# Whole-tile attention products, sample variances batched with the slots, first-convolution groups moved to other units

## The chip, the cores and the metric

One core of a Trainium2 chip runs the program. The metric is the device time of one execution in microseconds. PE is TensorE, DVE is VectorE, ACT is ScalarE, POOL is GpSimd, and SP is SyncE, which here only issues DMAs.

## What is computed

```python
h = x[:, None, :]                                  # 64 samples of 20000
for w, g, b, s in zip(conv_ws, ln_gs, ln_bs, strides):   # 7 convolutions to 128 channels
    h = _conv1d(h, w, s)
    h = jax.nn.gelu(layernorm_over_channels(h) * g + b, approximate=False)
h = layernorm(h) * fln_g + fln_b;  h = h @ proj_w + proj_b     # 62 tokens of 192 per sample
h = h + linear_attention(layernorm(h))             # q (k^T v) per head, no softmax
h = h + mixture_of_experts(layernorm(h))           # 4 + 4 experts, with capacity
```

Convolution 0 has one input channel and stride 5, the others go from 128 to 128 channels. The attention has 192 channels (12 heads of 16), so its weights are cut into a chunk of 128 rows and one of 64.

## The kernel before

Samples go in 32 pairs. Everything runs out of on-chip memory, and one loop body handles one pair. In it eleven *units* (`UNITS`) make 18 *slots* (`SLOTS`, numbers k = 0 to 17). A unit of layers 1 to 3 makes two slots of 500 columns by five steps: `odd`, `mid`, `even`, `second`, `square`. A unit of layers 4 to 7 is one step, `single`. Units 0 to 10 are, by their slots: 0 and 1; 2 and 3; 4 and 5; 6; 7; 8 and 9; 10 and 11; 12 and 13; 14 and 15; 16; 17. The layers overlap between pairs: layer 7 of a body belongs to an earlier pair.

Each slot passes through: products on PE (line 1314), sum with a shared product on DVE (`add_shared`, L941), square on ACT (L708), `colsum` on PE (L1378, the variance by a ones vector, four 128x32 tiles side by side, into bank ps_v), the inverse square root for a batch of six slots on DVE (`statistics`, written `newton`, in three pieces: four, four and five instructions, L900 to L914), `bcast` on PE (L1388, spreads the factors over 128 partitions, into the one bank ps_r), `normalise` on DVE (L954) and Gelu on ACT (`finish`, L718). `bcast` of slot k comes LAG = 8 slots after its products. DVE also makes two differences per unit (L933) that the products `even` and `second` need.

Convolution 0 of the next pair: `zmm` (L1271) and `products` (L831) give the summands of each position's variance; `psum` (L1278) sums them into ps_w with the *data* as stationary operand; `rsqrt` (L813 to L825) works on a 125x64 block and, in its last instruction, spreads the result to 125x1024; `pbc` (L1286) transposes that to sample layout; `samples` (L835, written `xnorm`) multiplies. Then four groups `l0` of four 32x128 tiles (L1303) write the banks ps_c, ps_a and ps_w, and ACT evicts each with Gelu (`l0_gelu`, L686).

Attention of a pair is nine steps `att` 0 to 8 between PE and DVE or ACT: through bank ps_a, steps 4 to 8 in the next body. Their second chunk uses 64 rows (`[0:CB]`) or 64 columns.

The order is written out by hand: `EXTRA` says, for each unit, after which step (`first`, `early`, `half`, `even`, `mid`, `late`, `last`) an extra step stands, `L0_AFTER` after which units the groups of convolution 0 stand. All engines follow this one order (`order`), each taking its own steps, in program order; semaphores tie them together.

After the loop `finish_order` ends the last pairs (four attention passes more), and then comes the mixture of experts, some 500 us. The change doesn't touch that.

Of the kernel before, what the change touches and what calls it, by code (L numbers as in the profile page):

```python
# [26 lines left out]
BLK = Q // 2  # L27
QUAD = 32
# [36 lines left out]
def slots_of(unit):  # L65
# [16 lines left out]

BATCH = 6
PARTS = 3
NB = NS // BATCH

# [5 lines left out]
L0_AFTER = {5: 0, 6: 1, 7: 2, 8: 3}  # L92
PREP = ("zmm", "prod", "psum", "rsqrt", "pbc", "xnorm")
# [3 lines left out]
EXTRA = {0: {"first": "z", "early": "c-2 c-1 n-0 n-1", "mid": "a4"},  # L97
# [10 lines left out]

KINDS = {"z": "zmm", "y": "prod", "s": "psum", "q": "rsqrt", "b": "pbc", "w": "xnorm", "a": "att", "x": "ln",
# [3 lines left out]
def tile_of(n):  # L113

    g, q = n // GROUPS, n % GROUPS
    return (n + 1) % RES0, g // 2, 2 * q + g % 2, q


def order(first, with_next):
# [3 lines left out]
    def extra(u, where):  # L123
        for word in EXTRA[u].get(where, "").split():
            what, arg = KINDS[word[0]], word[1:]
            before = arg[0:1] == "-" or what in ("att", "ln") and int(arg) >= LATE_ATT
            if before and first or what in PREP and not with_next:
                continue
            if what == "newton":
                out.append((what, (-1 if before else int(arg[0]), int(arg[1]))))  # L130
            else:
                out.append((what, int(arg or 0)))

    def bcast(k):
        if k >= 0 or not first:
            out.append(("bcast", k))

    evictions = []
    for u, unit in enumerate(UNITS):
        k = UNIT_AT.index(u)  # L140
        extra(u, "first")
        if unit[0] <= PAIRED:
# [10 lines left out]
            evictions = []  # L153
            if u in L0_AFTER and with_next:
                out.append(("l0", L0_AFTER[u]))
                evictions = [("l0_gelu", n) for n in range(GROUPS * L0_AFTER[u], GROUPS * (L0_AFTER[u] + 1))]
# [3 lines left out]
        else:  # L160
# [3 lines left out]
            evictions = []  # L164
        extra(u, "last")
    return out
# [58 lines left out]
def batch_of(k):  # L225

    if k < NS:
        return k // BATCH, k % BATCH, BATCH
    at = NS
    for step, units in enumerate(LAST):  # L230
        n = sum(len(slots_of(unit)) for unit in units)
        if k < at + n:
            return NB + step, k - at, n
        at += n


# [27 lines left out]
def audio_tower(nc, xt, w0, wc, aff, projw, projb, wqkv, bq, bkv, wproj, bproj, wr, br, w1, b1, w2, b2,  # L264
                ident, center, ones, onesc, gmask, rmask, mmask, amask, valid, bmask, tri, iota, ids, select, partm,
                xs_dram, yc_dram, yu_dram, out):
    with ExitStack() as ctx:
# [6 lines left out]
        def sem(name):  # L274
# [22 lines left out]
        rmask_sb = sb("rmask_sb", [XR, HALF])  # L297
# [18 lines left out]
        views = {"wcv": (P, NTAP, C), "wmid": (P, PAIRED, C), "center_sb": (P, P), "w0c": (P, HALF, PITCH), "w0t": (XR, P),  # L316
                 "w0r": (XR, 2, P), "projw_sb": (P, C2), "projb_sb": (P, C2), "wqkv_sb": (P, 2, 3 * C2),
                 "bkv_sb": (P, 2 * C2), "wproj_sb": (P, 2, C2), "bproj_sb": (P, C2), "vv": (P, BLK), "y0": (P, BLK), "na": (P, BLK), "nb": (P, BLK), "c2": (P, BLK), "d2": (P, BLK),
                 "rstd": (P, BLK), "rest": (P, BLK),
                 "nt": (P, 4, 4 * 2 * HALF), "hb": (P, C2), "hp": (P, C2), "xn": (P, 2 * P),  # L320
                 "xnT": (P, 2, P), "qT": (P, 2, P), "kv": (P, 2 * C2), "km": (P, 2, C2), "ms": (P, 2, C2),
                 "oT": (P, 2, P), "x2T": (P, 2, P)}
        size_of = {name: int(np.prod(shape[1:])) for name, shape in views.items()}
        n_work = (6 + YCOPIES + 5) * N + 4 * 2 * XR
# [17 lines left out]
        wcv, center_sb, w0c, w0t, w0r = view("wcv"), view("center_sb"), view("w0c"), view("w0t"), view("w0r")  # L342
        projw_sb, projb_sb, wqkv_sb, bkv_sb = view("projw_sb"), view("projb_sb"), view("wqkv_sb"), view("bkv_sb")
        wproj_sb, bproj_sb, nt = view("wproj_sb"), view("bproj_sb"), view("nt")
# [6 lines left out]
        km, ms, oT, x2T = view("km"), view("ms"), view("oT"), view("x2T")  # L351
# [66 lines left out]
        prstd_ready = sem("prstd_ready")  # L418
# [64 lines left out]
        zrow = sb("zrow", [P, C2])  # L483
# [8 lines left out]
        NEWTON = 9  # L492
        N_WLOADS = 32
# [22 lines left out]
        def _(sp):  # L516
            for dst, src in [(id_sb[:], ident), (mean_sb[:], onesc), (gmask_sb[:], gmask), (rmask_sb[:], rmask),
# [3 lines left out]
                             (select_col[:], select), (partm_sb[:], partm), (wcv[:, 0:TAP0[7], :], wc), (wcv[:, TAP0[7], :], ident),  # L521
# [29 lines left out]
            for c in range(0, TILES, 2):  # L551
                sp.dma_start(xs_dram[c * P:(c + 2) * P, :].rearrange("(a p) n -> p a n", p=P),
                             zrow[:].unsqueeze(1).to_broadcast([P, 2, C2])).then_inc(cleared, 16)
# [57 lines left out]
        def _(pool_e):  # L611
# [9 lines left out]
            nc.gpsimd.memset(zrow[:], 0.0).then_inc(inited, 1)  # L621
# [42 lines left out]
        def _(act):  # L664
# [57 lines left out]
            def body(i, first=False, with_next=True):  # L722
                for what, k in order(first, with_next):
# [6 lines left out]
                    elif what == "l0_gelu":  # L730
                        l0_tile(i + 1, k)
# [38 lines left out]
        def _(dve):  # L770
# [8 lines left out]

            dve.wait_ge(inited, 1)  # L780
# [22 lines left out]
            def rsqrt(i, piece):  # L803
                n = [3 * piece]

                def then(ins):
                    n[0] += 1
                    ins.then_inc(newton, 1)
                    dve.wait_ge(newton, i * NEWTON + n[0])
                v, y, a, c, d = pv[0:BLK, :], nt[0:BLK, 0, :], nt[0:BLK, 1, :], nt[0:BLK, 2, :], nt[0:BLK, 3, :]  # L810
                if piece == 0:
                    dve.wait_ge(psum_ready, i + 1)
                    then(nc.vector.tensor_scalar(v, ps_w[0:BLK, 0, 0:4 * 2 * HALF], EPS, EPS, ALU.add, ALU.max))  # L813
                    then(nc.vector.tensor_scalar(y.bitcast(I32), v.bitcast(I32), -0.5, float(0x5F3759DF), ALU.mult, ALU.add))
                    then(nc.vector.tensor_tensor(a, y, y, ALU.mult))
                elif piece == 1:
                    then(nc.vector.tensor_tensor(c, a, v, ALU.mult))
                    then(nc.vector.tensor_scalar(d, c, 0.375, -1.25, ALU.mult, ALU.add))
                    then(nc.vector.tensor_tensor(a, d, c, ALU.mult))
                else:  # L820
                    then(nc.vector.scalar_tensor_tensor(d, a, 1.875, y, ALU.add, ALU.mult))
                    then(nc.vector.scalar_tensor_tensor(a, d, -0.5, d, ALU.mult, ALU.mult))
                    then(nc.vector.tensor_tensor(c, a, v, ALU.mult))
                    wide_c = [BLK, 4 * 2 * HALF, PITCH]
                    nc.vector.scalar_tensor_tensor(prx[0:BLK].rearrange("p (m k) -> p m k", k=PITCH),  # L825
                                                   c.unsqueeze(2).to_broadcast(wide_c), 1.5,
                                                   d.unsqueeze(2).to_broadcast(wide_c), ALU.add, ALU.mult).then_inc(prstd_ready, 1)

# [4 lines left out]
            def samples(i):  # L833
                dve.wait_ge(pbc_ready, i + 1)
                nc.vector.tensor_tensor(xnorm, ps_w[0:XR, 0:2, 0:N], xin, ALU.mult).then_inc(xn_ready, 1)  # L835
# [52 lines left out]
            def statistics(i, batch, piece):  # L888

                Bn = i * NB + batch  # L890
                n = [4 * piece]

                def then(ins):
                    n[0] += 1
                    ins.then_inc(stat_seq, 1)
                    dve.wait_ge(stat_seq, Bn * STEPS + n[0])
                b = batch % NB
                if piece == 0:
                    dve.wait_ge(summed, i * NS + batch_end(batch))
                    then(ts(vv, ps_v[:, 0:BLK], EPS, None, ALU.add))  # L900
                    then(ts(y0.bitcast(I32), vv.bitcast(I32), -0.5, float(0x5F3759DF), ALU.mult, ALU.add))
                    then(tt(na, y0, y0, ALU.mult))
                    then(tt(nb, na, vv, ALU.mult))
                elif piece == 1:
                    then(stt(na, nb, -10.0 / 3.0, nb, ALU.add, ALU.mult))
                    then(stt(d2, na, 5.0, y0, ALU.add, ALU.mult))
                    then(stt(na, d2, -0.5 * 0.375 ** 3, d2, ALU.mult, ALU.mult))
                    then(tt(c2, na, vv, ALU.mult))
                else:
                    stt(high[:], c2, 1.5 * 0.375, d2, ALU.add, ALU.mult)  # L910
                    then(stt(rstd, c2, 1.5 * 0.375, d2, ALU.add, ALU.mult))
                    stt(second[:], high[:], partm_sb[:, 0:1], rstd, ALU.mult, ALU.add)
                    then(stt(rest, high[:], partm_sb[:, 0:1], rstd, ALU.mult, ALU.add))
# [730 lines left out]
```

## Time and profile before

| | us |
|---|---|
| median of 3 runs | 2813.31 (2807.32 to 2814.78) |
| profiled execution, time | 2818.0 |
| its span, first to last instruction | 2816.1 |
| PE busy, share of the span | 2492.4 (89%) |
| DVE, ACT busy | 1835.7 (65%), 1412.2 (50%) |

The profile shares the span among engines. `x16` on a PE row counts passes: an f32 product is two passes. A recorded duration reaches past the start of the next product, because matmuls are pipelined. What an operation takes from PE is the distance from its start to the start of what follows.

### The profile page before, as it was taken

To read this page: it belongs to the slowest core of one execution; us is meant where nothing else is said; L and a number is where in the kernel's file an instruction comes from. 1 tells how busy PE (TensorE), PEld (TensorE's weight loads), DVE (VectorE), ACT (ScalarE), POOL (GpSimd) and SP (SyncE) were. 2 spreads that over 40 slices of the span, in tenths; PEclk is the share of its full clock that TensorE was granted. 3 is DMA by queue.
4 is the path that set the end of the run, shared out by engine and by line. 5 is a ranking of instruction groups with operands and counts; after the bars stand their busy time and mean duration, and the time that the engine had idled before them with its cause. 6 is when DMAs were issued, how large, how long until landed. Compare 5 with 4: busy or idle time off the path is not lost.

```text
span 2816.1 us, 55216 instructions
## 1 busy us (share of the span) xinstructions
PE 2492.4 (89%) x16042; PEld 1412.7 (50%) x16043; DVE 1835.7 (65%) x4689; ACT 1412.2 (50%) x2437; POOL 180.3 (6%) x214
## 2 busy tenths in 40 slices
PE   3999999999999999999999999999999761899960
PEld 1444444444444444444444444444444331889960
DVE  2677777777777777777777777777777445553341
ACT  1556565666666656565555565656564310223320
POOL 2000000000000000000000000000000003022322
PEclk9999999999999999999999999999999655999985
DMA  4000000000000000000000000000000005112212
GB/s 135 6 5 5 5 5 5 7 6 5 5 5 5 5 5 5 5 5 5 5 5 5 5 7 5 5 5 5 5 0 1 1 1 184 40 62 69 74 47 68
DMA packets 59445, 57.64 MB, mean 20 GB/s; under 512 B 12520, under 2 KB 55368, under 8 KB 59280
## 3 DMA queue, kind: packets, MB, share of 16 engines
q1 hardware_dynamic: 53264, 44.59, 5.5%
q0 software_dynamic: 6144, 12.59, 1.6%
q8 instruction: 20, 0.33, 0.1%
q14 instruction: 17, 0.14, 0.0%
HBM read 35.61 MB, written 21.53 MB: 20 GB/s over the span
## 4 chain that ended last, share of the span: by engine, by line
PE 69%; DVE 16%; issue 8%; ACT 2%; SPq 1%; POOL 1%; DMA 1%; DVEq 1%; ACTq 0%; POOLq 0%
PE ps_y L1314 24%; PE ps_c L1314 7%; PE ps_c L1303 5%; PE ps_r L1388 5%; DVE pool L933 3%; PE ps_v L1378 3%; PE ps_r L1533 2%; PE ps_w L1271 2%; PE ps_c L1533 2%; DVE pool L954 2%; PE ps_w L1278 2%; PE ps_y L1523 2%; PE ps_w L1523 2%; PE ps_y L1524 2%; PE ps_w L1524 2%
## 5 line engine op out<-in xcount | busy, mean ns | idle before, releaser
L1314 PE MATMUL ps_y<-pool 128*128 128x500 f32 x1816 | 914.5, 606 | 11.8 <-DVE pool L933 9.4
L708 ACT ACTIVATE pool<-pool 128x500 f32<-128x500 f32 (+2 forms) x592 | 337.5, 570 | 392.7 <-DVE pool L941 388.2
L954 DVE TENSOR_TENSOR pool<-pool,ps_r 128x500 f32<-128x500 f32 (+2 forms) x592 | 360.6, 609 | 260.5 <-PE ps_r L1388 249.4
L718 ACT ACTIVATE pool<-pool,aff_sb 128x500 f32<-128x500 f32 (+2 forms) x557 | 424.2, 767 | 181.1 <-DVE pool L954 174.7
L941 DVE TENSOR_TENSOR pool<-ps_y,pool 128x500 f32<-128x500 f32 x454 | 307.1, 676 | 213.4 <-PE ps_y L1314 177.2
L1314 PEld LDWEIGHTS ps_y<-pool 128*128 128x128 f32 x1816 | 300.3, 190 | 257.1 <-issue 138.5
L1314 PE MATMUL ps_c<-pool 128*128 128x500 f32 (+2 forms) x1004 | 418.5, 522 | 3.9 <-ACT pool L702 1.3
L933 DVE TENSOR_TENSOR pool<-pool 128x500 f32<-128x500 f32 x454 | 286.5, 672 | 21.2 <-ACT pool L686 19.7
L1388 PEld LDWEIGHTS ps_r<-parts,select_sb 128*128 128x128 bf16 x2368 | 149.0, 100 | 283.1 <-issue 233.2
L1388 PE MATMUL ps_r<-parts,select_sb 128*128 128x125 bf16 (+2 forms) x2368 | 222.3, 216 | 63.5 <-DVE parts L914 33.3
L1314 PEld LDWEIGHTS ps_c<-pool 128*128 128x128 f32 x1004 | 174.5, 197 | 155.1 <-issue 103.8
L1378 PEld LDWEIGHTS ps_v<-pool,mean_sb 128*32 128x32 f32 x4736 | 102.7, 109 | 207.3 <-issue 125.9
L693 ACT ACTIVATE pool<-ps_c 128x500 f32<-128x500 f32 x227 | 131.8, 580 | 143.6 <-PE ps_c L1314 139.7
L1378 PE MATMUL ps_v<-pool,mean_sb 128*32 128x125 f32 (+2 forms) x4736 | 189.4, 267 | 4.5 <-ACT pool L708 4.5
L625 POOL TENSOR_TENSOR trs<-tv,mhalf 128x1 f32<-128x1 f32 x72 | 39.6, 549 | 2275.6 <-DVE tv L842 2275.6
L686 ACT ACTIVATE pool<-ps_w,aff_sb 128x500 f32<-128x500 f32 x256 | 182.6, 770 | 0.0
L686 ACT ACTIVATE pool<-ps_c,aff_sb 128x500 f32<-128x500 f32 x128 | 98.3, 768 | 155.7 <-PE ps_w L1303 155.7
L1303 PE MATMUL ps_c<-pool 32*128 32x500 f32 x256 | 144.5, 645 | 10.9 <-ACT pool L686 8.6
L1303 PE MATMUL ps_w<-pool 32*128 32x500 f32 x512 | 145.4, 645 | 0.0
L1303 PE MATMUL ps_a<-pool 32*128 32x500 f32 x256 | 144.6, 645 | 0.0
L762 ACT ACTIVATE pool<-ps_w 128x512 f32<-128x512 f32 (+1 forms) x62 | 30.5, 491 | 149.6 <-PE ps_w L1524 147.0
L686 ACT ACTIVATE pool<-ps_a,aff_sb 128x500 f32<-128x500 f32 x128 | 97.6, 762 | 0.0
(232 smaller groups left out, 3280.1 us busy)
## 6 DMA issues: line engine op xcount, KB each, us to landing
pool<-in_xt SPq DMA_DIRECT2D x480, 19.5 KB
xs_dram<-zrow SPq DMA_DIRECT2D x31, 192.0 KB, 2.9
pool<-xs_dram SPq DMA_DIRECT2D x62, 96.0 KB
pool<-in_w SPq DMA_DIRECT2D x8, 576.0 KB
yc_dram<-pool SPq DMA_DIRECT2D x34, 96.0 KB
pool<-in_w SPq DMA_DIRECT2D x8, 384.0 KB
out_dram<-h SPq DMA_DIRECT2D x16, 186.0 KB
yu_dram<-pool SPq DMA_DIRECT2D x28, 96.0 KB
```

What stands on the lines that cost most here:

```text
L686: nc.scalar.activation(act0[:, r, :, 0:Q], act_in, ACT.Gelu, bias=aff_sb[:, 1, 0:1], scale=aff_sb[:, 0, 0:1]).then_inc(l0_gelu, 1)
L693: nc.scalar.activation(shared, ps_c[:, 0:N], ACT.Identity).then_inc(c_done, 1)
L708: nc.scalar.activation(sq[:, k % 2, 0:n], ycp[:, k % YCOPIES, 0:n], ACT.Square).then_inc(sq_done, 1)
L718: nc.scalar.activation(dst, src, ACT.Identity if layer == 7 else ACT.Gelu, bias=aff_sb[:, 1, layer:layer + 1], scale=aff_sb[:, 0, layer:la ...
L933: nc.vector.tensor_tensor(wide(diff[:, at_d, a, :]), tile(layer, 2 * t + 4 * a), tile(layer, 2 * t + 2), ALU.subtract).then_inc(diff_ready, 1)
L941: nc.vector.tensor_tensor(ycp[:, k % YCOPIES, :], ps_y[:, 0 if first else 1, 0:N], shared, ALU.add).then_inc(added, 1)
L954: nc.vector.tensor_tensor(nrm[:, k % 2, 0:n], ycp[:, k % YCOPIES, 0:n], ps_r[:, 0:n], ALU.mult).then_inc(norm_done, 1)
L1303: last = mm(l0_banks[q][:, 0:N], w0r[rows, j % 2, :], xnorm[rows, h, :], start=True, stop=True)
L1314: return mm(wide(bank), w, rows, start=start, stop=stop)
L1378: last = mm(ps_v[QUAD * j:QUAD * (j + 1), 0:w], mean_sb[:, hot:hot + QUAD], sq[:, k % 2, j * w:(j + 1) * w], start=(row == 0), stop=(row = ...
L1388: last = mm(ps_r[:, j * w:(j + 1) * w], select_sb[:, j * BATCH + row, :], parts[:, batch % NB, 0:w], start=True, stop=True)
L1523: mm(at_f, w1_cur[k][:, 0, f * P:(f + 1) * P], xt_ch[k][:, 0, :], start=True, stop=False)
```

## The change

1. Attention: every product uses all 128 rows and 128 columns. The padding rows of the weights, `qT`, `oT` and the tails of `km` and `ms` are cleared once at the start.
2. Sample variances: `psum` now has the constant `rmask` (128x32) as stationary operand and the data as moving operand, and adds into ps_v, beside the slots' sums, in the four-tile form of `colsum`. The batches are shifted by two slots (`FIRST = 2`), and batch 0 (slots 2 to 7) carries the samples in rows 15 on. Its `statistics` are 156 columns wide instead of 125 (slot 7 stands in columns 125 on). `rsqrt` is gone (nine instructions and the spreading one). `pbc` takes its factors from `rstd` by a constant `spread`: eight products as before, but 64x128, two row halves writing two banks. One more constant is loaded (128x512).
3. Convolution 0: its groups stand after units 6, 7, 8 and, for the fourth, after unit 0 of the next body (before: 5, 6, 7, 8). The tile order changes with it. `EXTRA` is rewritten.

The steps of one body from unit 5 on, and unit 3 to 4, before and after (`n` is newton, `c` colsum, `g` an eviction of convolution 0):

```
before, units 3, 4: bcast-2 c4 c5 n0.0 single6 n0.1 pbc bcast-1 ln6 n0.2 single7
after,  units 3, 4: bcast-2 single6 ln6 att7 bcast-1 single7 c5
before, units 5, 6: odd8 c6 att7 mid8 xnorm even8 c7 bcast0 second8 l0.0 g0 g1 square9 bcast1
    odd10 mid10 att8 g2 g3 even10 c8 c9 bcast2 att0 second10 l0.1 g4 g5 square11 bcast3
after,  units 5, 6: c6 odd8 c7 n0.0 n0.1 mid8 even8 bcast0 second8 att8 square9 bcast1
    odd10 mid10 c8 c9 n0.2 even10 att0 pbc xnorm bcast2 second10 l0.0 g0 g1 square11 bcast3
before, unit 8 on: odd14 mid14 n1.2 g10 g11 even14 c12 c13 bcast6 att1 second14 l0.3 g12 g13
    square15 bcast7 bcast8 c14 att2 c15 g14 g15 single16 bcast9 att3 single17
after,  unit 8 on: odd14 mid14 att1 g6 g7 even14 bcast6 c13 n1.0 n1.1 second14 n1.2 l0.2 g8 g9
    square15 bcast7 att2 bcast8 g10 g11 single16 att3 c14 c15 bcast9 single17
```

```diff
+FIRST = 2
+BESIDE = AT[6, 0]
+SAMPLES_IN = (BESIDE - FIRST) // BATCH
-L0_AFTER = {5: 0, 6: 1, 7: 2, 8: 3}
+L0_ORDER = [1, 2, 3, 4, 5, 6, 7, 8, 0, 9, 10, 11, 12, 13, 14, 15]
+L0_AFTER = {6: 0, 7: 1, 8: 2, 0: 3}
+AHEAD = 3
...
+def columns_of(k):
+    _, row, _ = batch_of(k)
+    n = SPREAD.get(slot_of(k)[0], N) // 4
+    if k < NS and k % NS == BESIDE:
+        return row - 1, slice(BLK, BLK + n)
+    return row, slice(0, n)
...
                 elif what == "psum":
+                    first = isinstance(i, int) and i == 0
                     pe.wait_ge(prod_done, i + 1)
-                    for j in range(4):
-                        for h in range(2):
-                            c0 = (j * 2 + h) * HALF
-                            last = mm(ps_w[0:BLK, 0, c0:c0 + HALF], prod[:, h, j * BLK:(j + 1) * BLK], rmask_sb[:],
-                                      start=True, stop=True)
+                    for h in range(2):
+                        for j in range(4):
+                            last = mm(ps_v[QUAD * j:QUAD * (j + 1), 0:BLK], rmask_sb[:, HALF * (1 - h):HALF * (1 - h) + QUAD],
+                                      prod[:, h, j * BLK:(j + 1) * BLK], start=(first and h == 0), stop=(first and h == 1))
...
-                    pe.wait_ge(prstd_ready, i + 1)
+                    if isinstance(i, int) and i == 0:
+                        pe.wait_ge(newton, 9)
+                    else:
+                        pe.wait_ge(stat_seq, ((i - 1) * NB + SAMPLES_IN + 2) * STEPS)
                     for h in range(2):
-                        for j in range(4):
-                            m = 2 * j + h
-                            last = mm(ps_w[0:XR, h, j * BLK:(j + 1) * BLK], prx[0:BLK, m * XR:(m + 1) * XR],
-                                      id_sb[0:BLK, 0:BLK], start=True, stop=True)
+                        for j in range(2):
+                            for a in range(2):
+                                c0 = (2 * h + j) * BLK
+                                last = mm(ps_w[0:XR, a, c0:c0 + BLK], spread[64 * a:64 * (a + 1), 2 * h + j, :],
+                                          rstd[64 * a:64 * (a + 1), 0:BLK], start=True, stop=True)
...
                 elif k == 2:
-                    for c, w in ((0, P), (1, CB)):
-                        mm(ps_a[0:w, c * P:(c + 1) * P], wqkv_sb[:, 0, c * P:c * P + w], xnT[:, 0, :], start=True, stop=False)
-                        last = mm(ps_a[0:w, c * P:(c + 1) * P], wqkv_sb[0:CB, 1, c * P:c * P + w], xnT[0:CB, 1, :],
-                                  start=False, stop=True)
+                    for c in range(2):
+                        cols = slice(c * P, (c + 1) * P)
+                        mm(ps_a[:, cols], wqkv_sb[:, 0, cols], xnT[:, 0, :], start=True, stop=False)
+                        last = mm(ps_a[:, cols], wqkv_sb[:, 1, cols], xnT[:, 1, :], start=False, stop=True)
...
-                    last = mm(ps_a[:, 0:2 * C2], xnT[0:CB, 1, :], wqkv_sb[0:CB, 1, C2:3 * C2], start=False, stop=True)
+                    last = mm(ps_a[:, 0:2 * C2], xnT[:, 1, :], wqkv_sb[:, 1, C2:3 * C2], start=False, stop=True)
```

## Rows read from the trace of the kernel before

**Rows 1.** Stretches: us; busy PE, PEld, DVE, ACT, POOL; clock, DMA. Pair, finish.

```profile
989.40:1054.70 65.30, 63.15 (x409) 31.48 (x409) 48.29 (x118) 39.82 (x69) 1.10 (x2) 1.00 0.02 5
2130.00:2300.00 170.00, 131.70 (x707) 70.94 (x705) 89.48 (x259) 56.70 (x112) 4.39 (x8) 0.73 0.00 1
```

**Rows 2.** Waits of PE in that pair: us in total, times, longest.

```profile
PE ps_r L1388 <- DVE parts L914: 0.8, 2, 0.4
PE ps_r L1388 <- DVE pool L954: 0.7, 2, 0.5
```

**Rows 3.** Timeline of PE, start and duration in us: attention steps 5 and 6.

```profile
1003.77 0.39 PE L1418 MATMUL ps_a<-pool 128*128 128x64 f32 x2
...
1004.96 1.94 PE L1314 MATMUL ps_y<-pool 128*128 128x500 f32 x4
...
1006.96 0.55 PE L1422 MATMUL ps_a<-pool 128*128 128x192 f32 x2
1007.44 0.59 PE L1423 MATMUL ps_a<-pool 64*128 64x192 f32 x2
```

**Rows 4.** Timeline of PE: attention steps 2, 3 and 4 with what follows each.

```profile
1044.90 0.49 PE L1404 MATMUL ps_a<-pool 128*128 128x128 f32 x2
1045.32 0.49 PE L1405 MATMUL ps_a<-pool 64*128 64x128 f32 x2
1045.74 0.43 PE L1404 MATMUL ps_a<-pool 128*64 128x128 f32 x2
1046.10 0.43 PE L1405 MATMUL ps_a<-pool 64*64 64x128 f32 x2
1046.46 0.42 PE L1378 MATMUL ps_v<-pool,mean_sb 128*32 128x125 f32 x8
...
1048.02 0.86 PE L1408 MATMUL ps_a<-pool 128*128 128x384 f32 x2
...
1049.65 0.48 PE L1314 MATMUL ps_c<-pool 128*128 128x124 f32 x2
...
1054.90 0.44 PE L1412 MATMUL ps_a<-pool 128*128 128x128 f32 x2
...
1056.20 1.11 PE L1314 MATMUL ps_y<-pool 128*128 128x500 f32 x2
```

**Rows 5.** Timeline of PE: psum, 500-column products, two colsums, pbc, with what follows.

```profile
998.42 1.81 PE L1278 MATMUL ps_w<-rmask_sb,pool 128*125 128x8 f32 x16
1000.09 0.38 PE L1388 MATMUL ps_r<-parts,select_sb 128*128 128x125 bf16 x4
...
1001.20 1.00 PE L1314 MATMUL ps_c<-pool 128*128 128x500 f32 x2
1002.04 1.00 PE L1314 MATMUL ps_y<-pool 128*128 128x500 f32 x2
1002.97 0.63 PE L1378 MATMUL ps_v<-pool,mean_sb 128*32 128x125 f32 x16
...
1011.78 1.95 PE L1286 MATMUL ps_w<-id_sb,pool 125*128 125x125 f32 x16
1013.56 0.26 PE L1388 MATMUL ps_r<-parts,select_sb 128*128 128x31 bf16 x4
```

**Rows 6.** Timeline of PE: one bank of a group of convolution 0, both passes.

```profile
1034.53 0.68 PE L1303 MATMUL ps_c<-pool 32*128 32x500 f32 x1
...
1035.05 0.58 PE L1303 MATMUL ps_c<-pool 32*128 32x500 f32 x1
```

**Rows 7.** Groups by line, whole span: busy us, mean ns of one, idle us before.

```profile
L954 DVE TENSOR_TENSOR pool<-pool,ps_r 128x500 f32<-128x500 f32 (+2 forms) x592 | 360.6, 609 | 260.5 <-PE ps_r L1388 249.4
L941 DVE TENSOR_TENSOR pool<-ps_y,pool 128x500 f32<-128x500 f32 x454 | 307.1, 676 | 213.4 <-PE ps_y L1314 177.2
...
L686 ACT ACTIVATE pool<-ps_w,aff_sb 128x500 f32<-128x500 f32 x256 | 182.6, 770 | 0.0
...
L906 DVE SCALAR_TENSOR_TENSOR pool<-pool 128x125 f32<-128x125 f32 x102 | 29.6, 290 | 3.5
```

More of the change, by code:

```diff
@@ L27 @@
 BLK = Q // 2
+WIDE = BLK + 31
 QUAD = 32
@@ L91 @@
 GROUPS = 4
-L0_AFTER = {5: 0, 6: 1, 7: 2, 8: 3}
-PREP = ("zmm", "prod", "psum", "rsqrt", "pbc", "xnorm")
-EXTRA = {0: {"first": "z", "early": "c-2 c-1 n-0 n-1", "mid": "a4"},
[10 rows of a table removed]
-KINDS = {"z": "zmm", "y": "prod", "s": "psum", "q": "rsqrt", "b": "pbc", "w": "xnorm", "a": "att", "x": "ln",
+L0_ORDER = [1, 2, 3, 4, 5, 6, 7, 8, 0, 9, 10, 11, 12, 13, 14, 15]
+L0_AFTER = {6: 0, 7: 1, 8: 2, 0: 3}
+AHEAD = 3
+PREP = ("zmm", "prod", "psum", "pbc", "xnorm")
+EXTRA = {0: {"early": "a4", "late": "c-2 c-1"},
+         1: {"even": "c0 c1", "mid": "n-0"},
+         2: {"first": "z n-1 a5", "early": "n-2", "half": "c2 y", "last": "c3 s c4 a6"},
+         3: {"late": "x6", "last": "a7"},
+         4: {"last": "c5"},
+         5: {"first": "c6", "early": "c7 n00 n01", "late": "a8"},
+         6: {"half": "c8 c9 n02", "even": "a0 b w"},
+         7: {"late": "c10", "last": "x0 c11 c12"},
+         8: {"half": "a1", "mid": "c13 n10 n11", "late": "n12", "last": "a2"},
+         9: {"late": "a3 c14", "last": "c15"},
+         10: {}}
+KINDS = {"z": "zmm", "y": "prod", "s": "psum", "b": "pbc", "w": "xnorm", "a": "att", "x": "ln",
          "n": "newton", "c": "colsum"}
@@ L125, in extra @@
             what, arg = KINDS[word[0]], word[1:]
-            before = arg[0:1] == "-" or what in ("att", "ln") and int(arg) >= LATE_ATT
+            before = what == "colsum" and arg[0:1] == "-" or what in ("att", "ln") and int(arg) >= LATE_ATT
             if before and first or what in PREP and not with_next:
@@ L129, in extra @@
             if what == "newton":
-                out.append((what, (-1 if before else int(arg[0]), int(arg[1]))))
+                out.append((what, (-1 if arg[0] == "-" else int(arg[0]), int(arg[1]))))
             else:
@@ L136, in bcast, with l0_here @@
             out.append(("bcast", k))
+    def l0_here(u):
+        g = L0_AFTER.get(u, -1)
+        if g < 0 or g < AHEAD and not with_next or g >= AHEAD and first:
+            return []
+        out.append(("l0", g))
+        return [("l0_gelu", n) for n in range(GROUPS * g, GROUPS * (g + 1))]
     evictions = []
@@ L152, in order @@
             extra(u, "late")
[L153 to L156, printed above, removed]
+            evictions = l0_here(u)
             out += evictions[:2] + [("square", k + 1)]
@@ L163, in order @@
             out += evictions + [("single", k)]
-            evictions = []
+            extra(u, "late")
+            evictions = l0_here(u)
         extra(u, "last")
-    return out
+    return out + evictions
 def unit_steps(k):
@@ L888, in statistics @@
             def statistics(i, batch, piece):
-                Bn = i * NB + batch
+                Bn = i * NB + batch + 1
                 n = [4 * piece]
+                alone = isinstance(i, int) and i == -1
+                prepared = PAIRS if isinstance(i, int) and i == PAIRS - 1 else i + 2
+                count, base = (newton, 0) if alone else (stat_seq, Bn * STEPS)
+                w = WIDE if batch == SAMPLES_IN and not alone else BLK
                 def then(ins):
                     n[0] += 1
-                    ins.then_inc(stat_seq, 1)
-                    dve.wait_ge(stat_seq, Bn * STEPS + n[0])
+                    ins.then_inc(count, 1)
+                    dve.wait_ge(count, base + n[0])
@@ L904, in statistics @@
                 elif piece == 1:
[L905 to L908, printed above, removed]
-                else:
[L910 to L913, printed above, removed]
-                    last = stt(parts[:, b, :], second[:], partm_sb[:, 1:2], rest, ALU.mult, ALU.add)
+                    then(stt(at(na), at(nb), -10.0 / 3.0, at(nb), ALU.add, ALU.mult))
@@ new lines, in statistics @@
+                    then(stt(at(d2), at(na), 5.0, at(y0), ALU.add, ALU.mult))
+                    then(stt(at(na), at(d2), -0.5 * 0.375 ** 3, at(d2), ALU.mult, ALU.mult))
+                    then(tt(at(c2), at(na), at(vv), ALU.mult))
+                else:
+                    if batch == SAMPLES_IN + 1:
+                        dve.wait_ge(pbc_ready, prepared)
+                    stt(at(high), at(c2), 1.5 * 0.375, at(d2), ALU.add, ALU.mult)
+                    then(stt(at(rstd), at(c2), 1.5 * 0.375, at(d2), ALU.add, ALU.mult))
+                    if alone:
+                        return
+                    stt(at(second), at(high), partm_sb[:, 0:1], at(rstd), ALU.mult, ALU.add)
+                    then(stt(at(rest), at(high), partm_sb[:, 0:1], at(rstd), ALU.mult, ALU.add))
+                    last = stt(parts[:, b, 0:w], at(second), partm_sb[:, 1:2], at(rest), ALU.mult, ALU.add)
@@ L1387, in bcast @@
                 for j in range(4):
-                    last = mm(ps_r[:, j * w:(j + 1) * w], select_sb[:, j * BATCH + row, :], parts[:, batch % NB, 0:w],
+                    last = mm(ps_r[:, j * w:(j + 1) * w], select_sb[:, j * BATCH + row, :], parts[:, batch % NB, cols],
                               start=True, stop=True)
@@ L1606, in _constants @@
         "select": select,
+        "spread_rows": np.concatenate([(p[:, None] % 64 - QUAD * j - SAMPLE_ROW == rows[None, :] + HALF * h).astype(f)
+                                       for h in range(2) for j in range(2)], axis=1),
         "partm": -np.stack([p % QUAD % PARTS >= 1, p % QUAD % PARTS >= 2], axis=1).astype(f),
```

164 lines of the change are left out of this document (80 added, 84 removed), and 10 rows, old and new, of the table EXTRA.

## The prediction

> **What bounds the kernel now.** I read first the page's busy shares, then the stretches, the waits of PE inside one pair, and last PE's own timeline. In the stretch of one pair, cut at the same step at both ends, PE is busy for 63.15 of 65.30 us at a granted clock of 1.00, DVE for 48.29 and ACT for 39.82 [rows 1]. So the loop, some 32 x 65.3 = 2090 of the 2816 us, is bound by what PE executes, and only 65.30 - 63.15 = 2.15 us of a pair are idle. The waits that the profile can name are few: two on the last instruction of a batch's statistics (L914, 0.8 together) and two on a normalise (L954, 0.7) [rows 2]. What takes a product away from PE is therefore worth its full distance to the next start, as long as the order doesn't open new waits. That is the whole question of this change: it lightens PE and writes the order anew.
>
> **Attention with whole tiles.** The distances tell what the split products cost. Step 2 begins at 1044.90 and colsum follows at 1046.46: 1.56 us for four products, each of 0.36 to 0.42, though they stream only 128 columns [rows 4]. For a 128x128 product of 125 columns in an unbroken row of whole tiles the measure is pbc: eight products (16 passes) from 1011.78 to 1013.56, 0.22 each; and psum, with 8 columns only, still takes 1.67 / 8 = 0.21 each, so 0.21 is also the floor for a narrow product with a full-width weight load [rows 5]. So:
> - step 2: 4 x 0.22 = 0.88 for 1.56, saves 0.68.
> - step 3: 1049.65 - 1048.02 = 1.63 for two products of 384 columns. A 500-column product takes 0.84, from 1001.20 to 1002.04 [rows 5], so 384 columns take 0.64 and two 1.28: saves 0.35.
> - step 4: 1056.20 - 1054.90 = 1.30, four at 0.22: saves 0.42 [rows 4].
> - step 5: 1004.96 - 1003.77 = 1.19, four at 0.22 (half of them have 64 columns and stand on the floor): saves 0.31.
> - step 6: L1422 starts at 1006.96, L1423 ends at 1008.03 [rows 3]; some 0.17 of that end is drain, as where a product's record ends after the next start, so 0.90 for two products of 192 columns; whole tiles take 2 x 0.32: saves 0.25. The router product, with 8 columns, I leave out.
>
> Together 2.0 us for a pair. The bounds: 0 if the split costs nothing and the distance is the weights' own; 2.4 if the edges to the neighbours shrink too.
>
> The row that carries this is that the split products run one after another: 1044.90, 1045.32, 1045.74, 1046.10 [rows 4]. The Trainium skill, TensorEngine Tiling (Array Packing), section "Key Properties", says that a change of the tiling mode drains TensorE; that agrees with the 0.14 to 0.20 us by which each split product exceeds 0.22. Its section "Theoretical Speedup" speaks against the change: products with a small dimension of at most 64 should run up to twice as fast when cut into tiles. By that, filling up to whole tiles gives nothing away only if the pieces never overlap; the four starts say that they don't.
>
> **Sample variances.** psum goes from 1.67 us [rows 5] to 16 passes in the four-tile form between two colsums. Two colsums are 16 passes and record 0.63 us with entry and drain [rows 5]; as the form is already entered, I take 0.5. Saves 1.17; the bounds are 1.0 and 1.3.
>
> pbc keeps its eight products, but as 64x128 halves. No 64-row pair side by side is in the trace. The nearest rows are the 32x128 tiles of convolution 0: four tiles together take 0.52 for a pass [rows 6], where 500 columns alone need 0.84 / 2 = 0.42, so row tiles do run side by side and so do their weight loads. Then pbc is eight rounds of 0.11 (a pass of pbc: 1.78 / 16 [rows 5]), 0.88, with an entry and an exit of the form of some 0.1 each, what a pass of a group takes above 0.42: 1.05, saves 0.73. If the halves don't overlap it is 1.78 + 0.2, a loss of 0.2. I take 0.73, since the group's tiles [rows 6] are of the same kind, and keep -0.2 and +0.9 as ends.
>
> On DVE the ten instructions L813 to L825 go; the thirteen of batch 0 grow from 125 to 156 columns, at most 13 x 0.29 x 31 / 125 = 0.9 us if all of their 0.29 [rows 7] scaled. This is off the path on average, since DVE has 17 us free in a pair [rows 1]. The cover is gone where DVE's work bunches, and the new order does bunch it.
>
> **The new order.** I walk the two queues through the places that changed.
>
> Unit 8. All thirteen vector steps of batch 1 now stand between c13 and bcast8. DVE after c13: n1.0 and n1.1 are 8 x 0.32 (0.29 and 0.03 of wait) = 2.6, the sum of second14 0.68, n1.2 five times 0.32, 1.6, normalise of bcast7 0.61, and it starts 0.7 late behind the normalise of bcast6: 6.2 us [rows 7]. PE after c13: second14 1.7, l0.2 1.05, two passes of 0.52 [rows 6], bcast7 0.22, step 2 0.88: 3.85. Besides, step 2 now follows bcast7 at once, and waits until ACT has evicted the second tile of l0.2 from ps_a: two Gelus of 0.77 [rows 7] after the group, less bcast7, 1.3 us. Before, bcast8 and c14 stood there. The two overlap in part; PE idles 2.0 to 2.4 here, and I take 2.0.
>
> Unit 6. pbc waits for n0.2. DVE after the differences of unit 6 (0.6 each, like a sum) has n0.2 with 1.7, while PE goes through even10 0.84 [rows 5] and step 0 (192 columns, 0.32 and an entry): some 0.3 idle at pbc. l0.0 then needs xnorm, which covers 1000 columns, twice a sum's 0.6, behind the sum of even10 and step 0's own DVE instructions: another 0.3, an estimate.
>
> Units 3 and 4. pbc stood between single6 and single7 and covered ACT's copy out of ps_c; now only step 7 and bcast-1 do. 0.4 idle at single7. Queued behind it on PE are c5, c6 and unit 5; nobody else waits.
>
> Units 0 to 2. The group l0.3 moves from unit 8 to unit 0, and its two late Gelus ahead of even2. ACT has 25 us free in a pair [rows 1]; PE doesn't wait. SP's loads of the next pair still go out after xnorm and are needed at zmm; both moved back by about two units. POOL has only its two powers for a pair, in the same order as before.
>
> That is 3.0, and with 0.1 for small ones 3.1 us idle in place of 2.15: a loss of 0.95 for each pair.
>
> **Sum.** Per pair 2.0 + 1.17 + 0.73 - 0.95 = 2.95. The preparation stands in 31 bodies: 31 x 2.95 = 91.5. The last body has only the attention, 2.0. The finish has four more passes; PE is busy 131.7 of its 170 us [rows 1], so I count 4 x 2.0 x 0.77 = 6.2. Ahead of the loop psum and pbc come once more, shorter by 1.9, against one more load and a few clears before the first product: zero, 2 either way. The experts are untouched. In all 99.7: 2818.0 - 99.7 = 2718.3 for the profiled execution. That lies 0.17% above the median of the runs shown, so 2718.3 x 2813.31 / 2818.0 = 2714 us.
>
> **Rivals.**
> - *The halves of pbc don't overlap.* 0.93 x 31 = 29 us less gain: 2743. Against it stands the group of convolution 0 [rows 6]; for it, that no 64-row pair is in the trace.
> - *The order opens no net idle.* DVE has ten instructions less in a pair and at most 0.9 us more in those that grow, and the idle stays at 2.15: 0.95 x 31 = 29 more: 2685.
> - *The pieces of attention overlapped already*, two sharing the array. Then whole tiles save nothing: 36 x 2.0 = 72 less, 2786. Against it stand the four starts one after another [rows 4]. It is the outcome that the section "Theoretical Speedup" of TensorEngine Tiling (Array Packing) in the Trainium skill would lead to.
> - *DVE becomes the bound, and the kernel is slower.* From c7 through units 5 and 6 DVE has n0 (13 steps widened, 4.7 us), four sums, four normalises and the second unit's differences (6.4), steps 0 and 8 and xnorm (some 2.7): 13.8 us against some 12 on PE, where four products of each unit make 2 x 3.4 and the small steps the rest. Every microsecond that DVE is late at c7 is then paid at l0.0, and that lateness is carried into unit 8, where it is paid at bcast8. PE has 2.95 us to give for a pair; from a lateness of 3 us on the gain is gone, and with 3.6 it is 0.65 x 31 = 20 us slower, 2834. Against it: before c7, units 3 and 4 give DVE a rest, since PE is in single6 for three products of 0.84 [rows 5].
>
> **How the numbers follow.** Forecast 0.56; pbc without overlap 0.14; no net idle 0.17; attention already overlapped 0.06; DVE bound 0.07. The likeliest is 2714. The first three hold 0.87; with their own spread (the bounds of pbc and of the idle, each some 0.3 us for a pair, 10 us) the range from 2672 to 2765 leaves out the last two and a little of the others, together 2 in 10. All but the last are faster by far more than 0.3% (8 us), about what a measurement of this kernel can tell from no change. The DVE case in a milder form would end near zero, so 0.91 faster, 0.02 within, 0.07 slower.
>
> **What would show it.** In a pair of the changed trace PE busy should be near 59.3 and the pair near 62.3. Step 2 should take 0.9 from start to start, psum 0.5, pbc 1.05. The longest waits of PE should be at step 2 on ACT's eviction and at bcast8 on DVE, about 2 us together, with small ones at pbc and single7. A pair of 64 or more with PE busy below 60 would mean that DVE sets the pace; PE busy above 61 that the tiles were mis-costed.

## The result and the profile after

The changed kernel takes 2692.36 us (2688.67 to 2697.31), the kernel before 2814.05 beside it (2807.32 to 2817.0): a ratio of 0.9572 [0.9549, 0.9595], 122 us less. The forecast was 2714, range 2672 to 2765. The profiled execution spans 2695.5 us where it was 2816.1.

The page's first part of the kernel after, busy time and share of the span:

```profile
PE 2350.1 (87%) x16042; PEld 1352.8 (50%) x16043; DVE 1760.4 (65%) x4398; ACT 1393.0 (52%) x2437; POOL 180.0 (7%) x215
```

PE has lost 142 us of work and DVE 75. For a whole pair I now cut from the start of attention step 0 to its next start. Two neighbouring pairs of before, columns as in [rows 1]:

```profile
1157.19:1224.51 67.32, 65.17 (x415) 32.85 (x413) 48.68 (x119) 40.05 (x70) 1.10 (x2) 0.97 0.02 5
1224.51:1290.25 65.74, 63.60 (x416) 31.92 (x413) 48.71 (x119) 39.83 (x70) 1.10 (x2) 1.00 0.02 5
```

and two of after:

```profile
1034.24:1096.68 62.44, 59.83 (x413) 30.20 (x412) 46.12 (x109) 39.28 (x69) 1.09 (x2) 1.00 0.02 5
1096.68:1160.31 63.63, 61.21 (x413) 31.29 (x412) 46.08 (x109) 39.28 (x69) 1.09 (x2) 0.97 0.02 5
```

At full clock a pair went from 65.74 to 62.44: PE's work fell by 3.77 and its idle time rose from 2.14 to 2.61. In either kernel 8 of 30 pairs are longer, by 1.6 before and 1.2 after: their row shows a clock of 0.97, as PE runs a stretch of a few us at 1.2 GHz.

Where the 120.6 us of the two spans lie: 30 pairs 102.8 (66.16 on average to 62.73), ahead of the first step 0 9.4, from step 0 of the last body but one to the last router product 9.9, the experts 1.5 the other way. Some 2.8 of the 9.4 are not saved but moved to the end by this cut: before, `pbc` (1.78) and the first group of convolution 0 (1.05) stand ahead of a body's step 0, after they stand behind it.

PE's waits in the first of the two pairs after (us, times, longest), which answer to [rows 2]:

```profile
PE ps_a L1441 <- ACT pool L718: 1.3, 1, 1.3
PE ps_c L1347 <- ACT pool L734: 0.5, 2, 0.3
PE ps_r L1424 <- DVE pool L984: 0.5, 2, 0.2
PE ps_w L1319 <- DVE parts L944: 0.2, 1, 0.2
```

PE's timeline after, the operations that answer to [rows 3 to 5], in us from the start:

```profile
1011.82 0.33 PE L1454 MATMUL ps_a<-pool 128*128 128x64 f32 x2
...
1012.66 1.06 PE L1347 MATMUL ps_y<-pool 128*128 128x500 f32 x2
...
1018.57 0.61 PE L1307 MATMUL ps_v<-pool,rmask_sb 128*32 128x125 f32 x16
1019.00 0.40 PE L1413 MATMUL ps_v<-pool,mean_sb 128*32 128x125 f32 x8
1019.33 0.59 PE L1458 MATMUL ps_a<-pool 128*128 128x192 f32 x2
1019.75 0.49 PE L1459 MATMUL ps_a<-pool 128*128 128x192 f32 x2
1020.08 0.28 PE L1424 MATMUL ps_r<-parts,select_sb 128*128 128x62 bf16 x4
...
1034.90 1.16 PE L1319 MATMUL ps_w<-pool 64*128 64x125 f32 x16 [0.17 <-DVE parts L944]
1035.99 0.39 PE L1424 MATMUL ps_r<-parts,select_sb 128*128 128x125 bf16 x4
...
1054.29 0.49 PE L1441 MATMUL ps_a<-pool 128*128 128x128 f32 x2 [1.35 <-ACT pool L718]
1054.62 0.39 PE L1442 MATMUL ps_a<-pool 128*128 128x128 f32 x2
1054.84 0.39 PE L1441 MATMUL ps_a<-pool 128*128 128x128 f32 x2
1055.06 0.39 PE L1442 MATMUL ps_a<-pool 128*128 128x128 f32 x2
1055.69 0.39 PE L1424 MATMUL ps_r<-parts,select_sb 128*128 128x125 bf16 x4 [0.24 <-DVE pool L984]
1055.92 1.10 PE L1347 MATMUL ps_c<-pool 128*128 128x248 f32 x4
1056.86 0.81 PE L1444 MATMUL ps_a<-pool 128*128 128x384 f32 x2
1057.50 0.81 PE L1445 MATMUL ps_a<-pool 128*128 128x384 f32 x2
1058.24 0.63 PE L1413 MATMUL ps_v<-pool,mean_sb 128*32 128x125 f32 x16
...
1060.87 0.38 PE L1448 MATMUL ps_a<-pool 128*128 128x128 f32 x2
...
1061.71 1.06 PE L1347 MATMUL ps_c<-pool 128*128 128x500 f32 x2
```

Start to start, forecast in brackets: step 5 0.84 (0.88), psum 0.43 (0.5), step 6 0.75 (0.64), pbc 1.09 (1.05), step 2 0.33 and then 0.22 a product (0.88 in all), step 3 1.38 (1.28), step 4 0.84 (0.88). Step 2 starts with the announced wait for ACT's eviction. Its last product starts at 1055.06, and `bcast8` behind it waits only 0.24 for DVE.

### The profile page after: what moved, and what is told of

The parts are those of the page before. It is cut to its first block, busy times and chain, and to the rows that moved or that the text cites. A ratio compares the mean times of both kernels' runs of the same rounds, so it can differ in the third digit from the quotient of the medians.

```text
span 2695.5 us, 54720 instructions
## 1 busy us (share of the span) xinstructions
PE 2350.1 (87%) x16042; PEld 1352.8 (50%) x16043; DVE 1760.4 (65%) x4398; ACT 1393.0 (52%) x2437; POOL 180.0 (7%) x215
## 4 chain that ended last, share of the span: by engine, by line
PE 68%; DVE 17%; issue 6%; POOL 2%; ACT 2%; DVEq 1%; SPq 1%; DMA 0%; POOLq 0%; ACTq 0%
PE ps_y L1347 21%; PE ps_c L1347 12%; PE ps_v L1413 5%; PE ps_r L1424 5%; PE ps_c L1336 4%; DVE pool L984 3%; PE ps_r L1571 2%; PE ps_w L1300 2%; PE ps_c L1571 2%; PE ps_y L1561 2%; PE ps_w L1561 2%; PE ps_y L1562 2%; PE ps_w L1562 2%; DVE pool L963 2%; PE ps_w L1319 1%
## 5 line engine op out<-in xcount | busy, mean ns | idle before, releaser
L794 ACT ACTIVATE pool<-ps_y 128x512 f32<-128x512 f32 (+1 forms) x62 | 30.4, 490 | 132.5 <-PE ps_y L1562 132.5
```

## Experiments

Each kernel was timed against the kernel before. The period is the distance from one step 0 to the next on PE's timeline, in the loop; "half clock" is the time, in us, that PE's granted clock stood at 1.2 GHz in 30 periods. The "undisturbed" period is the shortest that recurs; in a_dve8 every period has half clock in it.

| kernel | median us | ratio to before | mean period | undisturbed | idle in it (median) | half clock |
|---|---|---|---|---|---|---|
| before | 2814.05 | 1 | 66.16 | 65.74 | 2.15 | 27 |
| after | 2692.36 | 0.9572 [0.9549, 0.9595] | 62.73 | 62.44 | 2.61 | 27 |
| b_whole | 2736.38 | 0.974 [0.9706, 0.9774] | 64.02 | 64.00 | 2.36 | 0 |
| a_split | 2770.95 | 0.9861 [0.9827, 0.9895] | 64.67 | 63.28 | 1.95 | 116 |
| a_pbc_full | 2720.09 | 0.9676 [0.9643, 0.9709] | 63.45 | 63.23 | 2.61 | 21 |
| a_att2late | 2746.81 | 0.9775 [0.974, 0.981] | 64.31 | 63.53 | 3.57 | 85 |
| a_l0_9 | 2762.24 | 0.9821 [0.9804, 0.9838] | 64.83 | 64.75 | 4.42 | 10 |
| a_dve | 2835.01 | 1.0088 [1.0067, 1.011] | 67.13 | 65.9 | 5.67 | 82 |
| a_dve1 | 2756.62 | 0.9797 [0.9757, 0.9838] | 64.84 | 63.61 | 3.28 | 102 |
| a_dve8 | 2816.63 | 1.0008 [0.9992, 1.0024] | 66.58 | 66.09 | 4.82 | 154 |
| a_unit8 | 2668.43 | 0.9488 [0.9472, 0.9505] | 62.11 | 62.12 | 2.23 | 0 |
| a_best | 2666.27 | 0.9476 [0.9458, 0.9495] | 61.91 | 61.92 | 1.91 | 0 |

**Attention alone, put in (b_whole) and taken out (a_split).** b_whole is before with the attention block of the change, a_split the changed kernel with the old block. From the edit of b_whole, one product:

```diff
...
-                        last = mm(ps_a[0:w, c * P:(c + 1) * P], wqkv_sb[0:CB, 1, c * P:c * P + w], xnT[0:CB, 1, :],
-                                  start=False, stop=True)
...
+                        last = mm(ps_a[:, cols], wqkv_sb[:, 1, cols], xnT[:, 1, :], start=False, stop=True)
...
```

> The kernel before with whole-tile attention products alone; order, sample variances and convolution 0 stay as they were. Theory W (the split products take PE time one after another, and each form change costs): 36 passes x 2.0 us less, 2814 - 72 = 2742, the pair at 63.7, PE idle unchanged near 2.15 for a pair. Rival O (the pieces overlapped, the gain of the change comes from the order and from the work taken off DVE): within 10 us of 2814.

> The changed kernel with the attention products cut into 128 and 64 again, all else as changed. Theory W: 2692 + 36 x 2.0 = 2764; a little less, 2750 to 2764, if the longer step 2 lies in the shadow of the wait for bcast8. Rival O: 2692 to 2700.

b_whole takes 78 us from before, a_split gives 79 back to after. The rest of the change, variances and order together, is worth 44 (2736.38 - 2692.36); no run parts these two. One pair of b_whole at full clock:

```profile
1124.27:1188.27 64.00, 61.64 (x415) 31.88 (x413) 48.73 (x119) 39.52 (x70) 1.10 (x2) 1.00 0.02 5
```

PE's work is 1.96 less than in the 65.74 us pair of before. The half clock is gone as well, 0.4 a pair on average. In a_split a pair at full clock is only 0.84 longer than in after:

```profile
1254.83:1318.11 63.28, 61.24 (x414) 30.34 (x413) 46.17 (x109) 39.37 (x69) 1.10 (x2) 1.00 0.02 5
```

PE's work is 1.41 more there, but its idle time 0.57 less. Half clock makes the rest: the mean is 1.94 longer. So the total is about the same twice, but not the make-up.

**pbc with whole rows (a_pbc_full).** Its products take all 128 rows, so both halves of a factor block are summed and the sample factors are other numbers.

```diff
-                                last = mm(ps_w[0:XR, a, c0:c0 + BLK], spread[64 * a:64 * (a + 1), 2 * h + j, :],
-                                          rstd[64 * a:64 * (a + 1), 0:BLK], start=True, stop=True)
+                                last = mm(ps_w[0:XR, a, c0:c0 + BLK], spread[:, 2 * h + j, :],
+                                          rstd[:, 0:BLK], start=True, stop=True)
```

> The changed kernel with the eight products of pbc over all 128 rows instead of 64-row halves. Each then sums two rows, so the samples are scaled by other factors than in the reference; count, columns and banks of the products are the same. Theory H (two row halves run side by side): pbc goes from 1.09 back to about 1.78 us, 0.7 x 31 = 21 us longer, 2713. Rival (they don't, and pbc is short for another reason): within 5 us of 2692.

PE's row of pbc in it, to set beside the one above:

```profile
1176.11 2.05 PE L1319 MATMUL ps_w<-pool 128*128 128x125 f32 x16 [0.17 <-DVE parts L944]
```

The record is 2.05 us where the halves have 1.16, an undisturbed period 0.79 longer, 27.7 us in all. A product of 64 rows alone is not shorter for its rows (0.42 for L1405, 64x128, in [rows 4]), so the row halves overlap. From the kernel before to the one after, `pbc` went from 1.78 to 1.09: 0.69 of the forecast 0.73.

**Step 2 behind bcast8 (a_att2late).** Before, `bcast8` and `c14` stood ahead of step 2 and covered ACT's eviction.

```diff
-         8: {"half": "a1", "mid": "c13 n10 n11", "late": "n12", "last": "a2"},
-         9: {"late": "a3 c14", "last": "c15"},
+         8: {"half": "a1", "mid": "c13 n10 n11", "late": "n12"},
+         9: {"mid": "a2", "late": "a3 c14", "last": "c15"},
```

> The changed kernel with attention step 2 behind bcast8 instead of ahead of it, as in the order before. Theory D (in unit 8 it is DVE's thirteen vector steps that end last, and step 2 fills a part of the time in which PE waits for them): bcast8 starts no earlier, step 2's 0.9 us comes on top, 0.9 to 1.3 x 31 = 28 to 40 us longer, 2720 to 2732, and the one wait before bcast8 is 2.5 to 2.8 us. Rival E (the wait of step 2 for the eviction by ACT is the loss): 1.35 x 31 = 42 us shorter, 2650.

PE's longest waits in one pair:

```profile
PE ps_r L1424 <- DVE pool L984: 3.0, 2, 2.7
PE ps_c L1347 <- ACT pool L734: 0.3, 1, 0.3
```

The wait at step 2 is gone, and the one at `bcast8` on DVE takes its place, twice as long: the two waits overlap, as the prediction had it, and DVE ends last. The sign is as expected, the size is not. An undisturbed period is 1.09 longer, 34 us for 31, which would be 2726; the other 21 go with half clock, 85 us of it where after has 27.

**The fourth group of convolution 0 in its own body (a_l0_9).**

```diff
-L0_AFTER = {6: 0, 7: 1, 8: 2, 0: 3}
-AHEAD = 3
+L0_AFTER = {6: 0, 7: 1, 8: 2, 10: 3}
+AHEAD = 4
```

> The changed kernel with the fourth group of convolution 0 at the end of its own body, after unit 10, instead of after unit 0 of the next. Theory S (the place matters since steps on ps_a and ps_c wait for the two Gelus behind a group): step 4 then comes 0.9 us after the group and waits for the second Gelu, some 0.6 to 0.9 us, 31 x 0.75 = 19 to 28 us longer, 2711 to 2720. Rival (the place is indifferent, PE has the same work): within 5 us of 2692.

PE's longest waits in one pair:

```profile
PE ps_c L1336 <- ACT pool L734: 1.4, 1, 1.4
PE ps_a L1441 <- ACT pool L718: 1.4, 1, 1.4
PE ps_a L1448 <- ACT pool L718: 0.5, 1, 0.5
```

70 us slower, far more than expected. The group needs bank ps_c, out of which ACT still copies single17's result (1.4); step 4 then needs ps_a, which ACT still evicts (0.5). In the changed kernel the step of unit 0 lies between. Of the 2.31 us by which an undisturbed period grew, 1.81 is idle time; the other 0.5 stays open. So the place of this group is worth more than any other single move that was tried.

**DVE's lighter load (a_dve, a_dve1, a_dve8).** The prediction said that DVE's relief is off the path on average. a_dve puts twelve small instructions at the place of psum:

```diff
+                    elif what == "psum":
+                        for x in range(12):
+                            nc.vector.tensor_tensor(extra1[:], id_sb[:, 0:64], id_sb[:, 64:128], ALU.mult).then_inc(newton, 1)
+                            dve.wait_ge(newton, i * 12 + (10 + x))
```

a_dve1 puts one long instruction there (its edit is below), and a_dve8 the same one into unit 8, behind the second piece of batch 1's statistics:

```diff
+                    elif what == "psum":
+                        nc.vector.tensor_reduce(extra1[:, 0:NTAP], wcv[:], AX_X, ALU.add).then_inc(newton, 1)
+                        dve.wait_ge(newton, i + 10)
```

> The changed kernel with twelve short vector instructions more for each pair, on data that nobody reads, at the place where psum stands: some 3.0 us of DVE, about what the change took off DVE. Theory P (the loop is bound by PE, DVE's relief is worth nothing by itself): within 5 us of 2692. Rival V (DVE ends the waits, so its relief is a good part of the gain): 1 us or more for each pair, over 2720.

> The changed kernel plus one VectorE instruction per pair that nobody reads: the sum over the 17x128 weights, 2.4 us by its duration ahead of the loop, at the place of the sample sums (unit 6). It stands for the ten small instructions that the change took away, and is one instruction, so that the loop's code hardly grows. Theory P (PE sets the pace, the lighter DVE is worth nothing here): 2692, at most 8 us more, ratio 0.957 to 0.960. Theory R (DVE's relief is part of the gain): 2.4 x 31 = 75 us more, 2767, ratio 0.983. In between, the share of 2.4 us that PE then waits in unit 6 tells how much slack DVE has there.

> The same instruction of 2.4 us, but in unit 8, behind the second piece of the statistics of batch 1, where the normalise ahead of bcast8 was the last to be done. If DVE has slack on average but none at this place (theory D): bcast8 comes 2 us later in each pair, 60 us, and some more where the clock falls after the longer idle: 2750 to 2775, ratio 0.977 to 0.986. If the queues level it out within the pair (theory P): at most 2710, ratio 0.963.

(The place of psum is the end of unit 2, ahead of step 6, not unit 6 as the expectation of a_dve1 has it. Before, the ten instructions stood in three pieces spread over unit 2.) a_dve gave no answer to its question. On DVE's timeline the first instruction of a pass comes 3.46 us after the one before, with nothing that it waits for, and so, by 3.4 to 3.8, in nearly every pass:

```profile
1333.03 1.27 DVE L964 TENSOR_TENSOR pool<-pool 128x500 f32<-128x500 f32 x2 [3.46 <-issue]
```

and the queue that loads code has 163 packets:

```profile
q14 instruction: 163, 1.34, 0.2%
```

The changed kernel has 17, and so has a_dve1. With twelve instructions more, code was loaded again in each pass of the loop. The Trainium skill, Runtime: NRT & Kernel Launch, section "Instruction fetch mechanics", says that a taken branch to code outside the part held on chip waits for a fetch; the trace agrees with its idle 3.46 us at the loop's start. So the 143 us that a_dve is slower hold this as well as the twelve instructions.

a_dve1 is free of that, and 64 us slower than after, most of the way to theory R. On DVE's timeline the added instruction stands between psum and step 6:

```profile
1241.84 2.42 DVE L993 TENSOR_REDUCE extra<-pool 128x17 f32<-128x2176 f32 x1
1244.49 0.36 DVE L890 TENSOR_TENSOR h<-ps_a,pool 128x192 f32 x1 [0.24 <-DVE extra L993]
...
1246.58 0.38 DVE L863 TENSOR_SCALAR pool<-pool,mv,trs 128x192 f32<-128x192 f32 x1
```

and PE's timeline shows who waits for it, the transposes of step 7:

```profile
1247.02 0.44 PE L1441 MATMUL ps_a<-id_sb,pool 128*128 128x128 f32 x2 [1.34 <-DVE pool L863]
```

In the changed kernel DVE waits 1.05 us for step 6 at this place:

```profile
1020.40 0.36 DVE L889 TENSOR_TENSOR h<-ps_a,pool 128x192 f32 x1 [1.05 <-PE ps_a L1459]
```

That is its whole slack: 2.42 - 1.05 = 1.37, and PE waits 1.34. Part of that other waits give back: an undisturbed pair has 0.90 more idle time and 0.27 more of PE's work, 1.17 together. The mean period rises by 2.11. The other 0.94 is half clock, 102 us of it: two pairs of a_dve1, the second with two stretches at 1.2 GHz:

```profile
1194.44:1258.05 63.61, 60.10 (x413) 30.17 (x412) 48.31 (x109) 39.18 (x69) 1.09 (x2) 1.00 0.02 5
1258.05:1324.26 66.21, 62.98 (x413) 31.54 (x412) 48.60 (x110) 39.27 (x69) 1.09 (x2) 0.95 0.02 5
```

In unit 8 (a_dve8) there is no slack at all. PE's longest waits in one pair:

```profile
PE ps_r L1428 <- DVE pool L985: 2.9, 2, 2.7
PE ps_a L1445 <- ACT pool L719: 1.4, 1, 1.4
```

`bcast8` waits 2.7 where it waited 0.24, the full 2.42 more, and the kernel is 124 us slower than after, as slow as before the change. Theory D had the place and the direction but not the size, 2750 to 2775. The mean period is 3.85 longer, of which idle time is 2.2; half clock, 154 us of it, is what the expectation had too small.

**Unit 8 written anew (a_unit8), and c5 earlier as well (a_best).** If DVE and ACT set PE's wait in unit 8, then starting batch 1's statistics earlier and putting `c14` ahead of step 2 should bring it back.

```diff
-         8: {"half": "a1", "mid": "c13 n10 n11", "late": "n12", "last": "a2"},
-         9: {"late": "a3 c14", "last": "c15"},
+         8: {"half": "c13 n10 a1", "mid": "n11", "late": "n12", "last": "c14 a2"},
+         9: {"late": "a3", "last": "c15"},
```

a_best has besides:

```diff
-         4: {"last": "c5"},
+         4: {"mid": "c5"},
```

> The changed kernel with colsum 13 and the first piece of batch 1 two steps earlier in unit 8, and colsum 14 ahead of attention step 2. Theory D (in unit 8 PE waits first for ACT's eviction, then for DVE's statistics): the wait at bcast8 (0.24) goes, colsum 14 fills 0.35 of the 1.35 us ahead of step 2; 0.4 us for a pair and fewer stretches at the lower clock, 12 to 24 us shorter, 2668 to 2680. Rival E (only the eviction matters): 0 to 5 us shorter.

> As a_unit8, and colsum 5 ahead of single7, into the wait for ACT's copy (0.33 us), at the cost of one more change to the four-tile form. Theory D: 0.1 to 0.2 us less for a pair than a_unit8, 3 to 6 us. Rival: the further form change eats it, within 2 us.

One pair of a_unit8, and one of a_best:

```profile
1088.18:1150.31 62.13, 59.90 (x414) 30.02 (x413) 46.10 (x109) 39.64 (x69) 1.10 (x2) 1.00 0.03 5
```

```profile
1208.31:1270.23 61.92, 60.01 (x413) 29.95 (x412) 46.10 (x109) 39.65 (x69) 1.10 (x2) 1.00 0.02 5
```

a_unit8 is 24 us faster than after. Of the 0.62 that its mean period is shorter, 0.3 is the undisturbed period and 0.3 the half clock, which no longer occurs. a_best shows 0.2 less in each pair, but its time can't be told from a_unit8's. Both beat the changed kernel. In a_unit8 the wait at `bcast8` in unit 8 is gone and step 2 still waits 1.0 for ACT; how the gain splits between the two moves was not tested.

## Why the prediction came out as it did

**Right.** PE bounds the loop, and what was taken from it was gained. Attention: 1.96 of work a pair in b_whole, forecast 2.0. The two variance steps, start to start: psum 1.67 - 0.43 = 1.24, pbc 1.78 - 1.09 = 0.69, together 1.93, forecast 1.90; PE's work from b_whole to after, which holds the new order as well, fell by 1.81. pbc's halves overlap (a_pbc_full); the rival of 2743 is out, and so is the one in which the attention's pieces overlapped already: b_whole alone gains 78 us. The Trainium skill, TensorEngine Tiling (Array Packing), section "Theoretical Speedup", promises up to twice the speed for small dimensions cut into tiles. The two cases here go by whether pieces that share the array follow each other: for pbc's halves the trace agrees (1.16 for 2.05), while attention's split products ran one after another [rows 4] and whole tiles were faster.

**The idle time was sized too high.** I forecast +0.95 a pair; it is +0.46. Unit 8 was 2.0 and is 1.35 + 0.24 = 1.59; single7 0.4 and is 0.33; pbc 0.3 and is 0.17. The 0.3 at l0.0 on xnorm did not come. Two waits of some 0.2 each came where the sum had 0.1 for small ones. In all it is 2.61 for 3.1: 0.49 a pair, 15 us of 31 pairs, where the forecast was 22 high. So in idle time the truth lies between the forecast and the rival of no net idle, 2685.

**What was saved of work was sized a little too high.** Steps 3 and 6 keep 0.1 each above what 384 and 192 columns should take. In all 3.77 a pair was saved, forecast 3.90. And a disturbed pair is longer by 1.2 after where it was 1.6 before, 0.1 a pair on average, which the sum didn't have. So the mean pair gained 3.43, forecast 2.95: 14 us in 30 pairs.

**The start and the end were mis-sized.** Outside the 30 pairs the sum had one more pair's 2.95, 2.0 for the last body, 6.2 for the finish and zero for the start: 11.2. There were 9.4 + 9.9 - 1.5 = 17.8, 6.6 more, and these with the 14 of the pairs are the 21 us by which the profiled execution (2697.3) came out below 2718.3. One term is the start, taken as zero: psum's record was 3.53 us there, twice the 1.81 of the loop [rows 5], and is 1.06; `pbc`'s was 3.78 and is 2.07. Why records there are twice as long stays open, as the granted clock of before's stretch from 30 to 66 us reads 1.00. The other is half clock behind the last full pairs: in b_whole the five distances from step 0 of the last body but one to the last step 0 of the finish add up to 14.4 us less than before (219.66 to 205.22), where five passes at 2.0 are 10, and half clock in them falls from 103 to 63 us. The new order gives back 6.4 of that (211.64), of which 2.8 are `pbc` and the group that the cut moves there. The miss of 22 us is 0.8% of the time, but a fifth of the gain (100 us forecast, 122 measured).

**The measure was cut wrong.** My window of 65.30 us was not a whole period, which is 65.74, and every fourth or so pair is 1.6 longer at half clock. I had read the clock of one undisturbed pair and took it for all of them. For this change the error was small, as before and after both have 27 us of half clock, though a disturbed pair costs 1.6 in one and 1.2 in the other. That they have the same amount is luck: b_whole has none and a_split 116. Measured on whole periods PE's work was 59.83 (announced 59.3) and the pair 62.44 (62.3).

**The sentence on DVE was wrong.** "This is off the path on average, since DVE has 17 us free in a pair": 2.4 us of DVE, about what the ten instructions took, put into the new order in one piece at the end of unit 2 cost 64 us, over half of what the whole change gained. The average says nothing there. What the relief was worth in the change as made is not shown by that: no run has the ten instructions back in their three pieces. Step 7 stands two units earlier than before, and between psum and step 6 DVE has 1.05 us of slack; in unit 8 it has none. In the order of before the ten instructions and step 6 had those two units before anyone waited. As a term of the sum the relief had the price zero. The DVE-bound rival, 2834, was wrong for the change as made. But it was not far: in a_dve8 2.4 us more in unit 8 take the gain away, where the rival had put the point at 3; 1.6 of the 3.85 us a pair are half clock, which the rival did not have.

## What to carry to other kernels

In this kernel a padded whole-tile product was cheaper than pieces that ran one after another, and row halves that ran side by side were cheaper still: read the start-to-start distances to see which it is. Slack of a second engine is to be read at each place from the gap before its instruction, and never from the average of its busy share. Where PE waits inside a loop, count the pairs in which the clock falls as well: an order that takes idle time away can give back more than its length (a_unit8: 0.38 less idle time, 0.62 less in the mean period).

## What the runs showed of the hardware that was not expected

- After waits PE ran at 1.2 GHz for a stretch, in some passes and not in others of the same loop. In the changed kernel all eight stretches begin 1.4 to 2.0 us after the start of step 2, behind its wait of 1.35; a_unit8, whose longest wait is 1.0, has none. But the length of the waits is not the whole cause. The kernel before, whose longest wait is 0.5, has 27 us too, each 2.6 us behind the wait of 0.47 at bcast8. a_l0_9 idles for 1.35 us twice in a pair and has 10 us in all. a_split has less idle time than a_unit8 (1.95 for 2.23) and 116. What else decides stays open.
- Where half clock grew with idle time, the period grew by more than the idle time: against the changed kernel's, 2.2 us more of it in a_dve8 made the mean period 3.85 longer, 0.67 more in a_dve1 made it 2.11 longer. It is no fixed ratio: in a_l0_9, with less half clock, 1.81 more made it 2.10 longer.
- Twelve more DVE instructions in the loop raised the packets of code loading from 17 to 163 and added an idle time of some 3.5 us on DVE at the loop's start, once per pass. The length at which that sets in was not measured.
